# Moving the mask forming of the first two steps: four masks on VectorE in pairs 25 to 28, and the second step's masks in pairs 31 to 33

## The chip, the cores and the metric

The kernel runs on one core of a Trainium2 chip. The metric is the device time of one execution in microseconds: the median of three runs of the kernel before is 909.68 us (909.62 to 910.54). A profiled execution, from which all rows below come, took 911.06 us, of which the profile's span covers 909.3 us; 1.8 us lie around the span.

## The reference, cut to what matters

```
h   = maximum(layernorm(x), 0)                     # x: 8192 x 256 float32
mask = (adj > 0)                                   # adj: 8192 x 8192 int32, 0 or 1
agg  = mask @ h / maximum(sum(mask, axis=1), 1)
out  = relu(concat([h @ W_self + b_self, agg @ W_nb + b_nb]) @ W_comb + b_comb)
y    = x + out
```

The weights are folded ahead: every row of h is projected once, to an "own" part of 256 columns and a neighbour part z of 256 columns, and what is left is mask @ z, scaled by the row's degree, added to the own part.

## The kernel before, in words

There are two stages. The first works through the 32 pairs of row tiles (one tile of each half of x in a pair). TensorE turns a normalized pair (`turn`, 4 transposes, L549) and projects it (`project`, 12 matmuls of 512 columns, L567). For pair j and those around it, ScalarE, VectorE and GpSimd run a loop over j each:

- ScalarE: `high_of_h(j+1)` (L446) takes the turned pair out of PSUM, `norm` (L439) normalizes a tile of pair j+3, `evict(j-1)` (L455) takes the projection out of PSUM, `high_of_t(j-2)` (L461) writes the upper half of its float16 split.
- VectorE: `low_of_h(j+1)` (L685), a `norm` of pair j+3 for even j (L679), `stats_of(j+8)` up to pair 23 (L641), `low_of_t(j-3)` (L691).
- GpSimd: a `norm` of pair j+3 for odd j (L388), `combine(j-1)` (L395 and L397: the sums that the next stage needs), and at the ends of batches a power for the variances (L382).
- SyncE: `store_own(j)` (L316) when pair j is evicted, and loads.

So `turn(28)` waits for the norms of pair 28, one of them on GpSimd, and `turn(j)` in general for `low_of_h(j-2)`, whose PSUM bank it takes again; `evict(j)` waits for the stores and for `low_of_t(j-3)`, whose buffer it takes again.

The second stage is 64 steps. A step multiplies a 256 x 2048 piece of the mask with z, by Strassen's seven products of 16 matmuls each (L625, in the order M4, M3, M5, M2, M6, M7, M1). Its mask comes as four blocks A22, A11, A12, A21 of 128 x 2048 int32, 1 MiB each, loaded by SyncE into four places of `stage` (L308). VectorE forms A22 and A11 straight into operand places (`form`, L704), ScalarE forms A12 and A21 into `plain` (`form`, L469), and VectorE makes the other five operands in three instructions (`difference`, L719, L722, L725). A load of step i into a place waits until the block of step i-1 there was formed. M4 and M3 need A22 and A11 alone; M5 and M6 need the first difference, M2 and M7 the second, M1 the third.

The first step's loads, masks and differences lie inside the first stage, at loop indices that the tables at L78 to L86 give; "pair j" below means loop index j of the engine's loop. Step numbers are counted from 0 in the code (`form(0, ...)` is the first step). After the last pair, SyncE waits until every own part has been stored, and then issues `load_again` (L321, L322: x and the own part of a pair of rows for the end of the step pair) and the blocks. Every engine takes its instructions in the order in which they stand.

At the end of two steps ScalarE copies products out (`copy_low_a` L520, `copy_low_b` L524), VectorE merges them (`merge_a` L735), and M4, M3, M5 and M2 of the next two steps wait for `merge_a`, since they start PSUM banks anew. In ScalarE's order `copy_low_a(1)`, of the third and fourth step, stands behind the masks A12 and A21 of the fifth and sixth step.

Of the kernel before, what the change touches and what calls it, by code (L numbers as in the profile page):

```python
# [10 lines left out]
U8 = mybir.dt.uint8  # L11
ALU = mybir.AluOpType
# [64 lines left out]

FORM_STEPS_S = {20: A12, 23: A21}  # L78
FORM_STEPS_V = {19: A22, 21: A11}
DIFFERENCE_STEPS = {29: 0, 30: 1, 31: 2}  # L80

NEXT_STEPS_V = {25: A22, 28: A11}

X_AHEAD = 14
LOAD_STEPS = {10: A22, 11: A11, 13: A12, 15: A21}
NEXT_LOADS = {20: (1, A22), 22: (1, A11), 23: (1, A12), 25: (1, A21), 27: (2, A22), 29: (2, A11)}  # L86

# [17 lines left out]
def graph_layer(nc, x, adj, w_self_t, w_nb_t, w_comb, b_cols_in, b_comb, out):  # L105
# [6 lines left out]
    with ExitStack() as ctx:  # L112
# [3 lines left out]
        def sem(name):  # L116
            return ctx.enter_context(nc.semaphore(name))
# [153 lines left out]
        formed_v = sem("formed_v")  # L271
        formed_s = sem("formed_s")
        operand_ready = sem("operand_ready")
        product_done = sem("product_done")
# [23 lines left out]
        def _(sp):  # L298
# [3 lines left out]
            def load_block(i, b):  # L302
                if i > 0:
                    if b in (A22, A11):
                        sp.wait_ge(formed_v, 2 * (i - 1) + 1 + (b == A11))
                    else:
                        sp.wait_ge(formed_s, 2 * (i - 1) + 1 + (b == A21))
                sp.dma_start(stage[:, b, :], adj[i * 4 + b, :, :]).then_inc(stage_full[b], DONE)  # L308
# [44 lines left out]
            load_again(0)  # L353
            load_block(2, A12)
            load_block(2, A21)
            load_step(3)
# [78 lines left out]
        def _(act):  # L435
# [63 lines left out]
            for j in range(PAIRS + 2):  # L499
# [7 lines left out]
                if j >= 2:  # L507
                    high_of_t(j - 2)
                if j in FORM_STEPS_S:
                    form(0, FORM_STEPS_S[j])  # L510

# [13 lines left out]

            form_both(1)
            form_both(2)
# [107 lines left out]
        def _(dve):  # L635
# [62 lines left out]
            def form(i, b):  # L698
# [3 lines left out]
                if i >= 2:  # L702
                    dve.wait_ge(product_done, 7 * (i - 2) + ORDER.index(n) + 1)
                dve.tensor_scalar(operand(i, o).bitcast(U8), stage[:, b, :], 0.0, float(MINUS_ONE_BYTE),  # L704
                                  ALU.is_gt, ALU.mult).then_inc(formed_v, 1)

            def difference(i, which):

# [5 lines left out]
                if which == 0:  # L714
                    if i >= 2:
                        dve.wait_ge(product_done, 7 * (i - 1))
                    dve.wait_ge(formed_v, 2 * (i + 1))
                    dve.wait_ge(formed_s, 2 * (i + 1))
                    dve.tensor_tensor(slots[i % 2][:, 0:2, :], plain[:, i % 2, :, :], twice(a11), ALU.bitwise_xor  # L719
# [117 lines left out]
            for j in range(PAIRS + 3):  # L837
# [12 lines left out]
                if j in FORM_STEPS_V:  # L850
                    form(0, FORM_STEPS_V[j])
                if j in NEXT_STEPS_V:
                    form(1, NEXT_STEPS_V[j])
                if j in DIFFERENCE_STEPS:
                    difference(0, DIFFERENCE_STEPS[j])

# [61 lines left out]
```

## Time and profile before

| | |
|---|---|
| median of 3 runs | 909.68 us |
| the profiled execution | 911.06 us, span 909.3 us |
| TensorE, matmul | 895.4 us busy (98% of the span) |
| VectorE | 641.4 us (71%) |
| ScalarE | 380.2 us (42%) |
| GpSimd | 93.7 us (10%), all in the first stage |
| granted clock of TensorE | 1.00 through all slices of the page but the last |
| DMA | 312.77 MB, 344 GB/s over the span |

The shares of busy time are means over both stages. In the first stage, up to 117 us, all four computing engines are busy; in the second, TensorE is busy nearly without a gap. The chain that ended last, which the page gives, covers only the few instructions behind the last matmul. So it is TensorE's idle time, one stretch at a time, that says where a change can act.

### The profile page before, as it was taken

The numbers are of one execution on the slowest core, as the hardware profiler recorded it, in microseconds if no ns is written. First come the engines' busy times: TensorE is split into PE (matmuls) and PEld (weight loads), VectorE is DVE, ScalarE is ACT, GpSimd is POOL, SyncE is SP. The second block draws the span as 40 slices with busy tenths as digits, with TensorE's granted clock in tenths as the row PEclk, the third lists the DMA queues.
The fourth block names the chain that finished last, engine by engine and source line by source line (L and its number), as shares of the span: only waits on it lengthen the run. The fifth ranks groups of instructions, "written<-read, shape, count | busy, mean of one in ns | idle before, by whom it ended". The sixth has DMA issues, their size and how long they took to land. (4 is left out here: it accounts for less than half of the span.)

```text
span 909.3 us, 18514 instructions
## 1 busy us (share of the span) xinstructions
PE 895.4 (98%) x7726; PEld 756.3 (83%) x7726; DVE 641.4 (71%) x1235; ACT 380.2 (42%) x326; POOL 93.7 (10%) x122
## 2 busy tenths in 40 slices
PE   8999899999999999999999999999999999999997
PEld 5555488888888888888888888888888888888886
DVE  5999866777766666667776767666666677667663
ACT  3999853333333333333333333333333333333320
POOL 3888830000000000000000000000000000000000
PEclk9999999999999999999999999999999999999999
DMA  6586779999999999999999999999999999999950
GB/s 214 174 284 236 264 249 407 399 407 406 372 373 374 391 380 383 375 364 374 368 375 380 365 368 371 386 377 389 377 376 371 377 375 366 371 376 371 372 209 13
DMA packets 61363, 312.77 MB, mean 344 GB/s; under 512 B 6880, under 2 KB 8032, under 8 KB 28512
## 3 DMA queue, kind: packets, MB, share of 16 engines
q1 hardware_dynamic: 60736, 311.06, 87.8%
q8 instruction: 61, 1.00, 0.4%
q10 hardware_dynamic: 544, 0.52, 0.2%
q14 instruction: 22, 0.18, 0.1%
HBM read 294.78 MB, written 16.78 MB: 343 GB/s over the span
## 5 line engine op out<-in xcount | busy, mean ns | idle before, releaser
L625 PE MATMUL banks<-t,operands 128*128 128x257 f16 x7168 | 786.2, 272 | 0.6 <-DVE work L735 0.6
L625 PEld LDWEIGHTS banks<-t,operands 128*128 128x128 fp8e4 x7168 | 695.3, 97 | 91.7 <-issue 0.9
L469 ACT ACTIVATE plain<-stage,few 128x2048 uint8<-128x2048 int32 x128 | 256.1, 2002 | 335.4 <-DMA stage<-in_adj_dram 335.4
L704 DVE TENSOR_SCALAR operands<-stage 128x2048 uint8<-128x2048 int32 x128 | 156.5, 1229 | 35.3 <-DMA stage<-in_adj_dram 35.2
L735 DVE TENSOR_TENSOR work<-banks,work 128x512 f32<-128x512 f32 x32 | 22.1, 691 | 151.9 <-ACT work L520 151.9
L719 DVE TENSOR_TENSOR operands<-plain,operands 128x1024 uint32<-128x1024 uint32 x64 | 78.4, 1226 | 51.4 <-PE banks L625 48.4
L567 PE MATMUL banks<-t,xh 128*128 128x512 f16 x384 | 87.6, 379 | 1.0 <-DVE xh L685 1.0
L722 DVE TENSOR_TENSOR operands<-plain,operands 128x1024 uint32<-128x1024 uint32 x64 | 78.2, 1222 | 0.0
L567 PEld LDWEIGHTS banks<-t,xh 128*128 128x128 f16 x384 | 37.5, 98 | 40.1 <-DVE xh L685 1.2
L520 ACT ACTIVATE work<-banks 128x516 f32<-128x516 f32 x32 | 19.2, 600 | 76.9 <-PE banks L625 76.9
L524 ACT ACTIVATE work<-banks 128x256 f32<-128x256 f32 x32 | 12.3, 383 | 85.3 <-PE banks L625 85.3
L725 DVE SCALAR_TENSOR_TENSOR operands<-operands 128x512 uint32<-128x512 uint32 x64 | 44.0, 688 | 0.0
L685 DVE SCALAR_TENSOR_TENSOR xh<-banks,xh 128x512 f16<-128x512 f32 x32 | 21.9, 684 | 5.8 <-ACT xh L446 5.8
L691 DVE TENSOR_TENSOR t<-operands,t 128x896 f16<-128x896 f32 x22 | 24.5, 1115 | 1.7 <-ACT t L461 1.6
L641 DVE BATCH_NORM_STATS2 few<-t 128x6 f32<-128x256 f32 x60 | 21.9, 411 | 4.4 <-DMA t<-in_x_dram 4.4
L455 ACT ACTIVATE operands<-banks 128x1024 f32<-128x1024 f32 x22 | 22.5, 1024 | 5.7 <-DVE t L691 3.0
L549 PEld LDWEIGHTS banks<-ident,t 128*128 128x128 f32 x120 | 14.3, 141 | 12.3 <-ACT t L439 4.2
L397 POOL TENSOR_TENSOR operands<-operands 128x256 f32<-128x256 f32 x22 | 23.8, 1082 | 1.7
L549 PE MATMUL banks<-ident,t 128*128 128x128 f32 x120 | 18.3, 275 | 4.8 <-DVE xh L685 1.8
L461 ACT ACTIVATE t<-operands 128x896 f16<-128x896 f32 x22 | 20.9, 948 | 3.1 <-POOL operands L397 3.1
L439 ACT ACTIVATE t<-t,few 128x256 f32<-128x256 f32 x30 | 17.8, 601 | 9.9 <-DVE few L673 9.9
L762 DVE SCALAR_TENSOR_TENSOR own<-own,c_row 128x512 f32<-128x512 f32 x32 | 21.9, 683 | 0.0
(65 smaller groups left out, 363.7 us busy)
## 6 DMA issues: line engine op xcount, KB each, us to landing
stage<-in_adj_dram SPq DMA_DIRECT2D x256, 1024.0 KB, 9.2
xh<-in_x_dram SPq DMA_DIRECT2D x32, 256.0 KB, 8.7
own<-out_dram SPq DMA_DIRECT2D x32, 256.0 KB, 9.8
out_dram<-xh SPq DMA_DIRECT2D x32, 256.0 KB, 5.8
t<-in_x_dram SPq DMA_DIRECT2D x30, 256.0 KB, 4.4
out_dram<-operands SPq DMA_DIRECT2D x22, 256.0 KB, 2.8
out_dram<-work SPq DMA_DIRECT2D x10, 256.0 KB, 2.9
plain<-in_x_dram SPq DMA_DIRECT2D x2, 256.0 KB, 6.4
```

Of the source, the lines that this page charges most:

```text
L397: pool.tensor_tensor(z[:, 5:7, :], z[:, 0:4:3, :], z[:, 4:5, :].to_broadcast([P, 2, P]), ALU.add).then_inc(combined, 1)
L455: act.activation(kept[j % RING][:, 0:4 * D].rearrange("p (a t w) -> p t a w", a=2, t=2), pair_ps[j % RING][:, :, :].rearrange("p t (a w) - ...
L469: act.activation(plain[:, i % 2, b - A12, :].bitcast(U8), stage[:, b, :], ACT.Sigmoid, bias=steep, scale=STEEP, saturate=False).then_inc(f ...
L549: mm = pe.transpose(turn_ps[j % 2][:, at:at + P], x_tile(j, t)[:, half * P:(half + 1) * P], ident[:, :])
L567: mm = pe.matmul(pair_ps[j % RING][:, t, :].rearrange("p (a n) -> p a n", a=2), h_t[:, j % RING, i, t, half, :], w12[:, w, half, :].rearra ...
L625: mm = pe.matmul(banks[:, n, 0:width], bytes_of[:, k, :], t16[:, KQ * h + k, SLOT[n], 0:width], start=(h == 0 and k == 0), stop=(h == 1 an ...
L691: dve.tensor_tensor(t16[:, j, :, P:D], kept_z(j), t16[:, j, :, 0:P], ALU.subtract).then_inc(t_low, 1)
L704: dve.tensor_scalar(operand(i, o).bitcast(U8), stage[:, b, :], 0.0, float(MINUS_ONE_BYTE), ALU.is_gt, ALU.mult).then_inc(formed_v, 1)
L719: dve.tensor_tensor(slots[i % 2][:, 0:2, :], plain[:, i % 2, :, :], twice(a11), ALU.bitwise_xor).then_inc(operand_ready, 1)
L722: dve.tensor_tensor(slots[i % 2][:, 2:4, :], plain[:, i % 2, :, :], twice(a22), ALU.bitwise_xor).then_inc(operand_ready, 1)
L725: dve.scalar_tensor_tensor(operand(i, O1), a22, SIGN_OFF, a11, ALU.bitwise_and, ALU.bitwise_xor).then_inc(operand_ready, 1)
L735: dve.tensor_tensor(prod_a[:, :, 0:P], banks[:, M2:M2 + 4, 0:P], prod_a[:, :, 0:P], ALU.add).then_inc(merged_a, 1)
```

## The change

- The first step's four masks are all formed by VectorE, one in each of the pairs 25 (A22), 26 (A11), 27 (A12) and 28 (A21). Before, VectorE formed A22 in pair 19 and A11 in 21, and ScalarE A12 in 20 and A21 in 23. A new function `form_plain` writes A12 and A21 to `plain` with a new semaphore `formed_p`.
- The first step's differences move from pairs 29, 30 and 31 to pairs 31 (the first) and 32 (the second and third).
- The second step's masks: ScalarE's move from behind the loop into pairs 31 (A12) and 32 (A21), VectorE's from pairs 25 and 28 to pair 33 (both).
- SyncE loads the second step's blocks in pairs 26 to 29, not 20 to 25. The third step's A22 and A11, which were loaded in pairs 27 and 29, are loaded behind `load_again(0)` with the step's other two.

```
-FORM_STEPS_S = {20: A12, 23: A21}
+FORM_STEPS_V = {25: A22, 26: A11}
...
+            def form_plain(b):
+
+                dve.wait_ge(stage_full[b], DONE)
+                dve.tensor_scalar(plain[:, 0, b - A12, :].bitcast(U8), stage[:, b, :], 0.0, 1.0,
+                                  ALU.is_gt, ALU.mult).then_inc(formed_p, 1)
...
             load_again(0)
-            load_block(2, A12)
-            load_block(2, A21)
+            load_step(2)
             load_step(3)
...
-                if j in FORM_STEPS_S:
-                    form(0, FORM_STEPS_S[j])
+                if j in NEXT_STEPS_S:
+                    form(1, NEXT_STEPS_S[j])
...
-            form_both(1)
             form_both(2)
...
+                for b in NEXT_STEPS_V.get(j, ()):
+                    form(1, b)
+                if j in PLAIN_STEPS_V:
+                    form_plain(PLAIN_STEPS_V[j])
+                for which in DIFFERENCE_STEPS.get(j, ()):
+                    difference(0, which)
```

VectorE from the end of pair 25's work to pair 28's, before (L685 `low_of_h`, L679 `norm`, L691 `low_of_t`, L704 the masks of the second step):

```order
L704 TENSOR_SCALAR operands<-stage 128x2048 [waits stage_full0]
L685 SCALAR_TENSOR_TENSOR xh<-banks,xh 128x512 [waits h_high]
L679 TENSOR_SCALAR t<-t,few 128x256 [waits shift_ready]
L691 TENSOR_TENSOR t<-work,t 128x7x128 [waits t_high]
L685 SCALAR_TENSOR_TENSOR xh<-banks,xh 128x512 [waits h_high]
L691 TENSOR_TENSOR t<-operands,t 128x7x128 [waits t_high]
L685 SCALAR_TENSOR_TENSOR xh<-banks,xh 128x512 [waits h_high]
L679 TENSOR_SCALAR plain<-plain,few 128x256 [waits shift_ready]
L691 TENSOR_TENSOR t<-operands,t 128x7x128 [waits t_high]
L704 TENSOR_SCALAR operands<-stage 128x2048 [waits stage_full1]
```

The same stretch after (L687, L681 and L693 are the same three functions, two lines further down; L706 is `form`, L712 `form_plain`):

```order
L706 TENSOR_SCALAR operands<-stage 128x2048 [waits stage_full0]
L687 SCALAR_TENSOR_TENSOR xh<-banks,xh 128x512 [waits h_high]
L681 TENSOR_SCALAR t<-t,few 128x256 [waits shift_ready]
L693 TENSOR_TENSOR t<-work,t 128x7x128 [waits t_high]
L706 TENSOR_SCALAR operands<-stage 128x2048 [waits stage_full1]
L687 SCALAR_TENSOR_TENSOR xh<-banks,xh 128x512 [waits h_high]
L693 TENSOR_TENSOR t<-operands,t 128x7x128 [waits t_high]
L712 TENSOR_SCALAR plain<-stage 128x2048 [waits stage_full2]
L687 SCALAR_TENSOR_TENSOR xh<-banks,xh 128x512 [waits h_high]
L681 TENSOR_SCALAR plain<-plain,few 128x256 [waits shift_ready]
L693 TENSOR_TENSOR t<-operands,t 128x7x128 [waits t_high]
L712 TENSOR_SCALAR plain<-stage 128x2048 [waits stage_full3]
```

A mask stands in each of the four pairs where it stood in the first and the last; each comes straight behind a `low_of_t`.

ScalarE at the end of the first stage, before (L455 `evict`, L461 `high_of_t`, L469 the masks of the second step, whose waits name `h_turned`, and of the third):

```order
L455 ACTIVATE operands<-banks 128x2x2x256 [waits combined,t_low,own_stored0,projected]
L461 ACTIVATE t<-work 128x7x128 [waits combined]
L455 ACTIVATE operands<-banks 128x2x2x256 [waits combined,t_low,own_stored1,projected]
L461 ACTIVATE t<-operands 128x7x128 [waits combined] x2
L469 ACTIVATE plain<-stage,few 128x2048 [waits h_turned,stage_full2]
L469 ACTIVATE plain<-stage,few 128x2048 [waits h_turned,stage_full3]
```

After (L458 `evict`, L464 `high_of_t`, L472 the masks):

```order
L458 ACTIVATE operands<-banks 128x2x2x256 [waits combined,t_low,own_stored0,projected]
L464 ACTIVATE t<-work 128x7x128 [waits combined]
L472 ACTIVATE plain<-stage,few 128x2048 [waits h_turned,stage_full2]
L458 ACTIVATE operands<-banks 128x2x2x256 [waits combined,t_low,own_stored1,projected]
L464 ACTIVATE t<-operands 128x7x128 [waits combined]
L472 ACTIVATE plain<-stage,few 128x2048 [waits h_turned,stage_full3]
L464 ACTIVATE t<-operands 128x7x128 [waits combined]
```

The first of the two masks stands ahead of the last pair's `evict`, the second ahead of the last `high_of_t`; both wait for a load.

SyncE from pair 27 on, before (L316 the stores of own parts, L308 the blocks, L321 and L322 `load_again`):

```order
L308 DMA stage<-in_adj_dram 128x2048 [waits formed_v]
L316 DMA out_dram<-operands 128x512 [waits evicted]
L316 DMA out_dram<-work 128x512 [waits evicted]
L308 DMA stage<-in_adj_dram 128x2048 [waits formed_v]
L316 DMA out_dram<-operands 128x512 [waits evicted] x2
L321 DMA xh<-in_x_dram 128x512 [waits own_stored1,own_stored2,own_stored0,projected]
L322 DMA own<-out_dram 128x512
L308 DMA stage<-in_adj_dram 128x2048 [waits formed_s] x4
```

After (L320, L312, L325 and L326 in the same sense; the first two blocks are the second step's A12 and A21):

```order
L312 DMA stage<-in_adj_dram 128x2048 [waits formed_p]
L320 DMA out_dram<-work 128x512 [waits evicted]
L312 DMA stage<-in_adj_dram 128x2048 [waits formed_p]
L320 DMA out_dram<-operands 128x512 [waits evicted] x2
L325 DMA xh<-in_x_dram 128x512 [waits own_stored1,own_stored2,own_stored0,projected]
L326 DMA own<-out_dram 128x512
L312 DMA stage<-in_adj_dram 128x2048 [waits formed_s] x2
L312 DMA stage<-in_adj_dram 128x2048 [waits formed_v] x2
L312 DMA stage<-in_adj_dram 128x2048 [waits formed_s] x2
```

Two blocks of the third step, those that wait for `formed_v`, have come from ahead of `load_again` to behind it.

## Rows read from the trace of the kernel before

**Rows 1.** Page, costliest groups: busy us, mean ns | idle us before them, releaser.

```profile
L625 PE MATMUL banks<-t,operands 128*128 128x257 f16 x7168 | 786.2, 272 | 0.6 <-DVE work L735 0.6
...
L704 DVE TENSOR_SCALAR operands<-stage 128x2048 uint8<-128x2048 int32 x128 | 156.5, 1229 | 35.3 <-DMA stage<-in_adj_dram 35.2
...
L685 DVE SCALAR_TENSOR_TENSOR xh<-banks,xh 128x512 f16<-128x512 f32 x32 | 21.9, 684 | 5.8 <-ACT xh L446 5.8
L691 DVE TENSOR_TENSOR t<-operands,t 128x896 f16<-128x896 f32 x22 | 24.5, 1115 | 1.7 <-ACT t L461 1.6
...
L397 POOL TENSOR_TENSOR operands<-operands 128x256 f32<-128x256 f32 x22 | 23.8, 1082 | 1.7
```

**Rows 2.** Timeline of TensorE: start us, length us, instruction, [idle us before it <-releaser].

```profile
82.01 2.75 PE L567 MATMUL banks<-t,xh 128*128 128x512 f16 x12
...
85.04 2.75 PE L567 MATMUL banks<-t,xh 128*128 128x512 f16 x12
...
88.48 2.75 PE L567 MATMUL banks<-t,xh 128*128 128x512 f16 x12
...
95.07 0.63 PE L549 MATMUL banks<-ident,t 128*128 128x128 f32 x4 [0.81 <-DVE t L679]
95.53 2.75 PE L567 MATMUL banks<-t,xh 128*128 128x512 f16 x12
100.11 0.63 PE L549 MATMUL banks<-ident,t 128*128 128x128 f32 x4 [1.82 <-DVE xh L685]
100.57 2.75 PE L567 MATMUL banks<-t,xh 128*128 128x512 f16 x12
...
117.42 49.28 PE L625 MATMUL banks<-t,operands 128*128 128x257 f16 x448
167.34 52.91 PE L625 MATMUL banks<-t,operands 128*128 128x257 f16 x481 [0.64 <-DVE work L735]
```

**Rows 3.** Timeline of ScalarE, pairs 23 and 24.

```profile
91.44 1.99 ACT L469 ACTIVATE plain<-stage,few 128x2048 uint8<-128x2048 int32 x1
93.34 0.59 ACT L446 ACTIVATE xh<-banks 128x512 f16<-128x512 f32 x1
```

**Rows 4.** Timeline of GpSimd: the norms of pairs 20 and 28, and a sum of combine.

```profile
70.72 1.49 POOL L388 TENSOR_SCALAR t<-t,few 128x256 f32<-128x256 f32 x1
...
77.39 1.54 POOL L397 TENSOR_TENSOR operands<-operands 128x256 f32<-128x256 f32 x1
...
97.31 2.54 POOL L388 TENSOR_SCALAR t<-t,few 128x256 f32<-128x256 f32 x1
```

**Rows 5.** Timeline of VectorE: two masks of the first stage.

```profile
78.26 1.75 DVE L704 TENSOR_SCALAR operands<-stage 128x2048 uint8<-128x2048 int32 x1
...
98.29 1.22 DVE L704 TENSOR_SCALAR operands<-stage 128x2048 uint8<-128x2048 int32 x1
```

**Rows 6.** Timeline of ScalarE: the last evict, masks of steps 3, 5 and 6, copy_low_a(1).

```profile
117.62 1.02 ACT L455 ACTIVATE operands<-banks 128x1024 f32<-128x1024 f32 x1 [0.41 <-PE banks L567]
...
129.19 2.00 ACT L469 ACTIVATE plain<-stage,few 128x2048 uint8<-128x2048 int32 x1 [3.00 <-DMA stage<-in_adj_dram]
...
150.13 2.00 ACT L469 ACTIVATE plain<-stage,few 128x2048 uint8<-128x2048 int32 x1 [7.99 <-DMA stage<-in_adj_dram]
...
163.99 2.00 ACT L469 ACTIVATE plain<-stage,few 128x2048 uint8<-128x2048 int32 x1 [0.48 <-DMA stage<-in_adj_dram]
165.89 0.58 ACT L520 ACTIVATE work<-banks 128x516 f32<-128x516 f32 x1
```

**Rows 7.** Timeline of SyncE's queue behind the last pair: load_again(0), then the blocks.

```profile
121.22 0.34 SPq L321 DMA_DIRECT2D xh<-in_x_dram  x1
...
124.32 12.08 SPq L308 DMA_DIRECT2D stage<-in_adj_dram  x6
```

**Rows 8.** Windows: from:to, length, busy us of PE, PEld, DVE, ACT, POOL, PEclk, DMA share, GB/s.

```profile
122.50:137.50 15.00, 15.00 (x139) 13.27 (x137) 8.53 (x8) 8.24 (x6) 0.00 (x0) 1.00 0.76 261
137.50:165.00 27.50, 27.50 (x253) 24.36 (x251) 17.78 (x34) 11.23 (x8) 0.00 (x0) 1.00 1.02 419
```

More of the change, by code:

```diff
@@ L75 @@
 A22, A11, A12, A21 = range(4)
-FORM_STEPS_S = {20: A12, 23: A21}
-FORM_STEPS_V = {19: A22, 21: A11}
-DIFFERENCE_STEPS = {29: 0, 30: 1, 31: 2}
-NEXT_STEPS_V = {25: A22, 28: A11}
+FORM_STEPS_V = {25: A22, 26: A11}
+PLAIN_STEPS_V = {27: A12, 28: A21}
+DIFFERENCE_STEPS = {31: (0,), 32: (1, 2)}
+NEXT_STEPS_V = {33: (A22, A11)}
+NEXT_STEPS_S = {31: A12, 32: A21}
 X_AHEAD = 14
 LOAD_STEPS = {10: A22, 11: A11, 13: A12, 15: A21}
-NEXT_LOADS = {20: (1, A22), 22: (1, A11), 23: (1, A12), 25: (1, A21), 27: (2, A22), 29: (2, A11)}
+NEXT_LOADS = {26: (1, A22), 27: (1, A11), 28: (1, A12), 29: (1, A21)}
 TURNS_AFTER = {1: (2, 3), 2: (4,), 3: (5,), 4: (6, 7)}
@@ L272, in graph_layer @@
         formed_s = sem("formed_s")
+        formed_p = sem("formed_p")
         operand_ready = sem("operand_ready")
@@ L305, in load_block @@
                         sp.wait_ge(formed_v, 2 * (i - 1) + 1 + (b == A11))
+                    elif i == 1:
+                        sp.wait_ge(formed_p, 1 + (b == A21))
                     else:
-                        sp.wait_ge(formed_s, 2 * (i - 1) + 1 + (b == A21))
+                        sp.wait_ge(formed_s, 2 * (i - 2) + 1 + (b == A21))
                 sp.dma_start(stage[:, b, :], adj[i * 4 + b, :, :]).then_inc(stage_full[b], DONE)
@@ L717, in difference @@
                     dve.wait_ge(formed_v, 2 * (i + 1))
-                    dve.wait_ge(formed_s, 2 * (i + 1))
+                    if i == 0:
+                        dve.wait_ge(formed_p, 2)
+                    else:
+                        dve.wait_ge(formed_s, 2 * i)
                     dve.tensor_tensor(slots[i % 2][:, 0:2, :], plain[:, i % 2, :, :], twice(a11), ALU.bitwise_xor
@@ L851, in _ @@
                     form(0, FORM_STEPS_V[j])
[L852 to L855, printed above, removed]
+                for b in NEXT_STEPS_V.get(j, ()):
[4 more added lines that the diff above has]
+                    difference(0, which)
             for n in range(RING):
```

## The prediction, written before the changed kernel ran

> **What bounds the kernel now.** I read the page's groups first. The second stage is TensorE's: 7168 matmuls, 786 of the span's 909 us, with 0.6 us of idle time in all [rows 1]. A step of 112 matmuls lasts 49.28 / 4 = 12.32 us [rows 2]. So nothing that VectorE, ScalarE or the DMA do there counts, unless it makes TensorE wait, and there is one such place, the 0.64 us before 167.34. The other place is the first stage, read next in TensorE's own timeline. A pair takes 85.04 - 82.01 = 3.03 us when nothing waits. From pair 21 (82.01) to pair 26 (100.57) lie five pairs and 18.56 us, 3.41 more than 5 x 3.03: 0.41 ahead of pair 23, 0.99 around the turn at 95.07, 2.01 around the turn at 100.11 [rows 2]. These 3.41 and 0.64 us are all that the change can reach for the better.
>
> **Where the 3.41 us come from.** The turn at 95.07 waited for a VectorE norm, which stands behind `low_of_h(25)`, which waited for ScalarE's `high_of_h(25)` at 93.34; and that started when the mask of 91.44 had ended [rows 2, 3]. The 0.41 ahead of pair 23 has a mask of VectorE in pair 21 in front of its norm. Both causes go with the masks. The turn at 100.11 is put down to `low_of_h` by the row, but turn 28 needs only `low_of_h(26)`, which was long done. The other thing it needs is GpSimd's norm of pair 28, which ended at 97.31 + 2.54 = 99.85, 0.26 us earlier [rows 2, 4]. That norm was long, 2.54 us against 1.49 for the norm of pair 20 at the same place eight pairs earlier [rows 4], because VectorE's `low_of_t` and then the mask of 98.29 ran beside it [rows 5].
>
> **VectorE and GpSimd hold each other up.** The mask at 78.26 took 1.75 us, the one at 98.29 took 1.22, the mean of 128 is 1.23 [rows 1, 5]; the sum of `combine` that ended at 78.93, inside the longer mask, had waited since 77.39 [rows 4]. So whichever is running goes on to its end and the other waits; at 78.3 GpSimd got its turn between two VectorE instructions, at 98.3 it did not. The Trainium skill (SBUF — State Buffer, section "SBUF: two separate sides") has this as an exclusive lock on a shared port pair, held for a whole instruction, for which the loser blocks fully. The 0.53 us extra here agrees with that, and it speaks against putting four masks into four neighbouring pairs that GpSimd needs too.
>
> **What the change does to the first stage.** Without ScalarE's masks (1.99 us each) and with VectorE's first one only in pair 25, all of the 3.41 us go at first. New waits come in their place, both at GpSimd.
> - Pair 28's norm. At pair 20's place it ran from 70.72 to 72.21 [rows 4]; eight undelayed pairs later (24.24 us) that is 94.96 to 96.45. It is wanted at 85.04 + 4 x 3.03 - 0.46 = 96.70, and with the 0.26 from norm to turn that is just in time. But VectorE's mask of pair 25 now stands there: nothing if GpSimd gets in first, 2.54 - 1.49 = 1.05 us if not. I take 0.6.
> - Pair 30's norm, wanted 6.06 us after pair 28's turn. In between GpSimd has two combines of two sums each and the norm itself. Free, a sum costs under its mean of 1.08 [rows 1] and nothing is late. Each behind one VectorE instruction, a `low_of_t` or one of the new masks, the larger sum takes 1.54 [rows 4], the smaller some 1.2 (my estimate, for half the elements), the norm 1.49: 2 x 2.74 + 1.49 = 7.0, or 0.9 late. If it is shut out twice more, as once at 98.3, it is 3 us late. I take 0.8.
>
> VectorE itself has just the time: `low_of_h`, `low_of_t` and a mask are 0.68 + 1.12 + 1.23 = 3.03 us by their means [rows 1], as much as a pair lasts, the statistics are over by pair 24, and the loop order leaves a pair's time between a `low_of_h` and the turn that needs it. So the second stage starts 3.4 - 1.4 = 2.0 us earlier; bounds are 3.4 (nothing new) and -0.6 (4 us of new waits).
>
> **What it does to the start of the second stage.** Call its first matmul S (117.42 before). ScalarE's mask now stands ahead of the last `evict`, 1.99 us of which 0.41 are idle today [rows 6]; so the last store, and `load_again(0)` behind it, come 1.5 us later than 121.22 - 117.42 = 3.8, at S + 5.3. The mask's block is loaded among stores, 1.25 MiB a pair, at 2.64 us a MiB (below) 3.3 us against 3.03, so ScalarE may find it up to 0.8 late; I take 0.3, S + 5.6. The first two steps bear this: `evict` of the last pair is wanted by M1 at S + 10.6, the last `low_of_t` at S + 12.3, the second step's differences at S + 15.8, and all fall 3 us or more earlier. The two blocks moved behind `load_again` are what costs. Today the DMA engines are 0.76 busy from 122.5 to 137.5 and full, at 419 GB/s, from 137.5 to 165 [rows 8]. The end of that run is what TensorE waits for: the sixth step's A21 lands at 163.99, its mask ends at 165.9, only then does ScalarE copy out the fourth step's products (165.89), VectorE merges, and the fifth step starts 0.64 late at 167.34 [rows 2, 6]. So an earlier S alone gives nothing there: the loads must be earlier too.
>
> After the change those loads, in order: the third step's first block, issued 0.8 us after `load_again(0)`, lands 4.9 us later as today (124.32 to 129.19 [rows 6, 7]), or 1.3 more as half a MiB is just ahead of it; I take 5.5. Then 13.75 MiB: three blocks of the third step, four of the fourth, half a MiB of `load_again(1)`, four of the fifth, a quarter MiB of a store, two of the sixth. From 150.13 to 163.99 the DMA took 13.86 us for 5.25 MiB, 2.64 each [rows 6]: 36.3 us. That is S + 5.6 + 0.8 + 5.5 + 36.3 = S + 48.2, against 163.99 - 117.42 = S + 46.6 today: 1.6 us later against S. The best case is S + 5.3 + 0.8 + 4.9 and 2.50 us a MiB from the 419 GB/s: S + 45.4, or -1.2. The worst is 0.8 late at the mask's block and 1.3 at the first: +2.8. TensorE's wait before the fifth step grows from 0.64 to 2.2 us.
>
> **The sum.** -3.4 + 1.4 + 1.6 = -0.4 us. Behind the fifth step nothing changes: no idle time follows in the 481 matmuls after 167.34, and loads and TensorE have moved by the same time. VectorE's other two masks (2 x 1.23) and the moved differences lie in TensorE's 12.3 us of the first step and beside ScalarE's last work; if that cover went, their first user, M5 at S + 3.5, would wait for up to 1.2. The profiled execution took 909.3 in the span and 1.8 around it, 1.4 more than the median; the difference carries over: 909.68 - 0.4 = 909.3 us.
>
> **Rivals.**
> - *GpSimd shut out (slower).* The two norms wait as at 98.3, and the combines too: 3.7 us of new waits, more than all that goes, and since evicts follow, the loads are 2.4 later against S: 909.68 - 3.4 + 3.7 + 2.4 = 912.4. It decides from 3.6 us of new waits on. For it: the 2.54 row. Against it: the 1.75 row, where GpSimd got in, and that VectorE waits too once `combine` is late, which frees GpSimd. Chance 0.16.
> - *The loads don't hold the fifth step (faster).* If they come at least 0.64 earlier against S, which the best case above allows, all of the first stage's gain stays and the 0.64 too: 909.68 - 2.0 - 0.64 = 907.0. For it: 419 GB/s over 27.5 us. Against it: the 2.64 us a MiB of landings in the same stretch. Chance 0.23.
> - *The masks are not what delays the third wait.* GpSimd's power for the last batch and its memsets also stand ahead of pair 28's norm; if they hold it by themselves, only 0.41 and 0.99 go and 0.7 come back at pair 30: 909.68 - 0.7 + 1.6 = 910.6, no change that can be told. Chance 0.12.
> - *Forecast:* 909.3, with 0.49, own range 907.9 to 911.0.
>
> A measurement of this kernel tells a change from none at about 0.2%, 1.8 us. Faster: 0.23 and 0.03 of the forecast's. Slower: 0.16 and 0.02. No change: the rest, 0.56. The range takes in the middle of the second rival and most of the first: 906.9 to 912.1.
>
> **What the changed profile would show.** No idle TensorE at the turns of pairs 25 and 27; a short one at pair 28's or 30's turn, released by GpSimd's L391 (the norm). Norms and sums of 1.2 to 1.6 us there; 2.5 would be the first rival. The first step at 115.4 or so. `load_again(0)` some 5.6 us behind it; full DMA engines from 8 to 48 us behind it; a wait of about 2.2 us before the fifth step, released by `merge_a`, with the sixth step's A21 landing at S + 48. No wait there would mean the second rival. A wait at the third step, or in the first step at M5, would prove my cover wrong.

## The result: slower, and where the time went

The changed kernel takes 914.07 us (median of six runs, 911.96 to 915.75) against 909.93 (909.62 to 910.54) for the kernel before beside it: a ratio of 1.0042, interval 1.0032 to 1.0053. By the medians that is 4.1 us slower, and outside the predicted range of 906.9 to 912.1. The profiled execution took 913.19 us, its span 911.4.

The group of the second stage's matmuls on the page of the changed kernel (busy us, mean ns | idle us before them, releaser):

```profile
L627 PE MATMUL banks<-t,operands 128*128 128x257 f16 x7168 | 787.9, 273 | 2.9 <-DVE work L746 2.9
```

Against [rows 1] the idle time before these matmuls has grown from 0.6 to 2.9 us, and the matmuls themselves are 1.7 us longer. The wait shows in TensorE's timeline of the changed kernel (columns as in [rows 2]), the longer matmuls in its clock further down:

```profile
93.53 2.75 PE L569 MATMUL banks<-t,xh 128*128 128x512 f16 x12
97.16 0.63 PE L551 MATMUL banks<-ident,t 128*128 128x128 f32 x4 [0.87 <-DVE xh L687]
97.62 2.75 PE L569 MATMUL banks<-t,xh 128*128 128x512 f16 x12
...
103.99 0.63 PE L551 MATMUL banks<-ident,plain 128*128 128x128 f32 x4 [0.59 <-DVE xh L687]
104.45 2.75 PE L569 MATMUL banks<-t,xh 128*128 128x512 f16 x12
...
115.25 24.72 PE L627 MATMUL banks<-t,operands 128*128 128x257 f16 x224
142.91 97.33 PE L627 MATMUL banks<-t,operands 128*128 128x257 f16 x871 [2.94 <-DVE work L746]
```

Of the waits of [rows 2], the one ahead of pair 23 and the one at turn 27 are gone; the one at turn 28, just ahead of pair 26, is 97.62 - 93.53 - 3.03 = 1.06 us instead of 2.01; and 0.77 us are new at turn 30 (104.45 - 100.65 - 3.03). The second stage starts at 115.25 instead of 117.42. The wait of 0.64 us before the fifth step is gone too. The new one is before the third step: two steps of 12.32 us end at 139.9, and its first matmul comes at 142.91.

What the third step waited for, first on VectorE (the last mask of the third step, the last of its differences, and `merge_a(0)` at L746):

```profile
137.88 1.23 DVE L706 TENSOR_SCALAR operands<-stage 128x2048 uint8<-128x2048 int32 x1 [1.25 <-DMA stage<-in_adj_dram]
...
141.48 0.69 DVE L736 SCALAR_TENSOR_TENSOR operands<-operands 128x512 uint32<-128x512 uint32 x1
142.08 0.69 DVE L746 TENSOR_TENSOR work<-banks,work 128x512 f32<-128x512 f32 x1
```

In VectorE's order `merge_a(0)` stands behind the third step's masks and differences. What it merges had been copied out long before (ScalarE's L523 below, 134.81 + 0.58). But the last mask waited for its block, so `merge_a(0)` ran at 142.08, and TensorE 0.83 us later. The loads, on SyncE (`load_again(0)` and the blocks) and on ScalarE (the first mask of the second step, the first of the third, `copy_low_a(0)`, and the second of the sixth):

```profile
121.64 0.34 SPq L325 DMA_DIRECT2D xh<-in_x_dram  x1
...
122.50 1.89 SPq L312 DMA_DIRECT2D stage<-in_adj_dram  x4
```

```profile
115.89 2.00 ACT L472 ACTIVATE plain<-stage,few 128x2048 uint8<-128x2048 int32 x1 [1.17 <-DMA stage<-in_adj_dram]
...
130.24 2.00 ACT L472 ACTIVATE plain<-stage,few 128x2048 uint8<-128x2048 int32 x1 [7.82 <-DMA stage<-in_adj_dram]
...
134.81 0.58 ACT L523 ACTIVATE work<-banks 128x516 f32<-128x516 f32 x1
...
165.34 2.00 ACT L472 ACTIVATE plain<-stage,few 128x2048 uint8<-128x2048 int32 x1 [0.43 <-DMA stage<-in_adj_dram]
```

`load_again(0)` went out 6.4 us after the second stage's start (115.25), and the third step's first block landed 15.0 us after it, 7.7 after its issue; before, in [rows 6, 7], 3.8, 11.8 and 4.9. The DMA windows say why there was so much left to load. Pairs 21 to 28, the kernel before and then the changed one (from:to, length, GpSimd's busy us, PEclk, DMA share, GB/s):

```profile
80.00:102.50 22.50, 20.19 (x22) 1.00 0.64 225
```

```profile
80.00:102.50 22.50, 20.73 (x23) 1.00 0.22 83
```

That is 225 - 83 = 142 GB/s less over 22.5 us, 3.2 MB or three blocks of 1 MiB. One of the three is made up in the next 15 us, again before and then changed:

```profile
102.50:117.50 15.00, 11.53 (x11) 1.00 0.73 260
```

```profile
102.50:117.50 15.00, 11.09 (x15) 1.00 0.87 325
```

(325 - 260) GB/s x 15 us are 1.0 MB. So two blocks are missing when the second stage starts, and they come later. The second stage's start in the changed kernel (columns as in [rows 8]):

```profile
122.50:130.00 7.50, 7.50 (x71) 6.66 (x69) 4.82 (x5) 0.00 (x0) 0.00 (x0) 1.00 0.88 296
130.00:137.50 7.50, 7.50 (x71) 6.63 (x69) 1.23 (x1) 4.49 (x3) 0.00 (x0) 1.00 1.02 424
137.50:165.00 27.50, 24.56 (x210) 20.87 (x209) 21.27 (x36) 10.28 (x6) 0.00 (x0) 0.94 1.01 419
```

From 130 on the DMA is at 419 to 424 GB/s, with nothing to spare, where the kernel before still had 0.24 of it free until 137.5 [rows 8]. The Trainium skill (HBM Reference, section "Specifications (TRN2)") gives about 425 GB/s for one core that streams alone, bounded by its 16 DMA engines; the 424 here agree.

The last column but two is the granted clock: 0.94 in the last window. In stretches of 1 us, TensorE alone, changed kernel (from:to, length, PE busy, granted clock, DMA share, GB/s):

```profile
142.00:143.00 1.00, 0.09 (x1) 0.97 1.03 434
143.00:144.00 1.00, 1.00 (x6) 0.50 1.07 451
144.00:145.00 1.00, 1.00 (x6) 0.50 0.95 397
145.00:146.00 1.00, 1.00 (x7) 0.50 0.97 387
146.00:147.00 1.00, 1.00 (x10) 0.82 1.04 412
147.00:148.00 1.00, 1.00 (x12) 1.00 1.14 442
```

Right behind the wait TensorE has 1.2 instead of 2.4 GHz for 3.4 us, and the rows count 6 matmuls a us instead of 12 (those that reach over the edge of a row stand in both): half of 3.4, 1.7 us, are lost. They are the 1.7 by which the matmuls are longer.

### The profile page after: what moved, and what is told of

It is laid out like the page before. It is cut to its first block and busy times, and to the rows that moved or that the text cites. A ratio compares the mean times of both kernels' runs of the same rounds, so it can differ in the third digit from the quotient of the medians.

```text
span 911.4 us, 18514 instructions
## 1 busy us (share of the span) xinstructions
PE 896.4 (98%) x7726; PEld 757.0 (83%) x7726; DVE 641.7 (70%) x1237; ACT 376.6 (41%) x324; POOL 91.9 (10%) x122
## 5 line engine op out<-in xcount | busy, mean ns | idle before, releaser
L472 ACT ACTIVATE plain<-stage,few 128x2048 uint8<-128x2048 int32 x126 | 252.3, 2002 | 328.6 <-DMA stage<-in_adj_dram 326.9
L706 DVE TENSOR_SCALAR operands<-stage 128x2048 uint8<-128x2048 int32 x128 | 155.3, 1225 | 28.6 <-DMA stage<-in_adj_dram 28.6
L746 DVE TENSOR_TENSOR work<-banks,work 128x512 f32<-128x512 f32 x32 | 22.1, 691 | 152.2 <-ACT work L523 152.2
L523 ACT ACTIVATE work<-banks 128x516 f32<-128x516 f32 x32 | 19.2, 600 | 89.7 <-PE banks L627 89.7
L693 DVE TENSOR_TENSOR t<-operands,t 128x896 f16<-128x896 f32 x22 | 25.2, 1145 | 2.3 <-ACT t L464 2.3
L458 ACT ACTIVATE operands<-banks 128x1024 f32<-128x1024 f32 x22 | 22.5, 1021 | 4.5 <-DVE t L693 2.4
L687 DVE SCALAR_TENSOR_TENSOR xh<-banks,xh 128x512 f16<-128x512 f32 x32 | 21.9, 683 | 3.2 <-ACT xh L449 3.2
L464 ACT ACTIVATE t<-operands 128x896 f16<-128x896 f32 x22 | 20.8, 946 | 1.8 <-POOL operands L400 1.7
```

The lines of the kernel that those rows point to most:

```text
L458: act.activation(kept[j % RING][:, 0:4 * D].rearrange("p (a t w) -> p t a w", a=2, t=2), pair_ps[j % RING][:, :, :].rearrange("p t (a w) - ...
L472: act.activation(plain[:, i % 2, b - A12, :].bitcast(U8), stage[:, b, :], ACT.Sigmoid, bias=steep, scale=STEEP, saturate=False).then_inc(f ...
L693: dve.tensor_tensor(t16[:, j, :, P:D], kept_z(j), t16[:, j, :, 0:P], ALU.subtract).then_inc(t_low, 1)
L746: dve.tensor_tensor(prod_a[:, :, 0:P], banks[:, M2:M2 + 4, 0:P], prod_a[:, :, 0:P], ALU.add).then_inc(merged_a, 1)
```

## The experiments

The ratios are to runs of the kernel before on the same chip (medians 910.02 for e1 to e4, 910.37 for e5 to e8, 910.14 for e9 to e12). Rows in this section are of TensorE's timeline unless said otherwise.

**e1_loads_back: the changed kernel, with the third step's A22 and A11 loaded ahead of `load_again(0)` again.**

```
-NEXT_STEPS_V = {33: (A22, A11)}
+NEXT_STEPS_V = {30: (A22,), 31: (A11,)}
...
-NEXT_LOADS = {26: (1, A22), 27: (1, A11), 28: (1, A12), 29: (1, A21)}
+NEXT_LOADS = {26: (1, A22), 27: (1, A11), 28: (1, A12), 29: (1, A21), 30: (2, A22), 31: (2, A11)}
...
-            load_step(2)
+            load_block(2, A12)
+            load_block(2, A21)
```

> The changed kernel, with the third step's A22 and A11 loaded ahead of load_again again (for that VectorE forms the second step's A22 and A11 in pairs 30 and 31, not 33). Theory (the two late blocks are the cause: they make the third step's differences late, merge_a stands behind them, TensorE waits 2.9 us and then runs at half clock for 3.4 us): no wait at the third step, no half-clock stretch, second stage still starts near 115.3, at most 1 us of wait at the fifth step; 906.5 to 908.5 us, and the runs agree again within 1 us. Rival (the masks' new places in the first stage are the cause, or the DMA is as late whatever the order): a wait of 2 us or more at the third or fifth step stays, with the half clock behind it; 911 us or more.

Measured 915.26, ratio 1.0057 (1.0045 to 1.0069). The theory fell. The waits, before the third and the fifth step, and SyncE's `load_again(0)`:

```profile
141.96 7.20 PE L628 MATMUL banks<-t,operands 128*128 128x257 f16 x64 [1.85 <-DVE work L747]
...
170.17 738.63 PE L628 MATMUL banks<-t,operands 128*128 128x257 f16 x6720 [2.91 <-DVE work L747]
```

```profile
124.36 0.33 SPq L325 DMA_DIRECT2D xh<-in_x_dram  x1
```

`load_again(0)` now went out at 124.36 instead of 121.64: putting two blocks in front of the queue pushes back what is behind them, and part of the lateness only moved to the fifth step. But what was left to load is not the whole of it, as the DMA had room in between (window as above, e1):

```profile
125.00:137.50 12.50, 0.00 (x0) 1.00 0.69 231
```

In the changed kernel it is 0.98 busy there. From 125.7 to 135.7 SyncE issued no block in e1: next in its order is the fourth step's A12, whose place is free only when ScalarE has formed the third step's A12 (133.69 + 2.00), while the places of A22 and A11 were free from 130.1 on. How much of the 2.91 us the later queue makes and how much its order, this run does not separate.

**e2_orders and e3_merge_first: the changed kernel with other orders.** e3 moves `merge_a(0)` on VectorE ahead of the third step's masks; e2 does that and moves ScalarE's `copy_low_a(1)`, (2) and (3) one mask pair forward.

```
             differences(1)
+            merge_a(0)
             form(2, A22)
...
-                copy_low_a(r)
+                if r not in (1, 2, 3):
+                    copy_low_a(r)
...
                         form_both(i)
+                    if i == 2 * r + 4 and r + 1 in (1, 2, 3):
+                        copy_low_a(r + 1)
```

> The changed kernel with all of its loads and masks as they are; only two orders are changed: VectorE's merge_a(0) stands ahead of the third step's masks and differences, and ScalarE's copy_low_a(1), (2) and (3) stand one step's masks earlier. Theory (it is the engines' order that hands the late loads on to TensorE): differences of the third step still end near 142, but M5 needs the first of them only at 143.4, so no wait at the third and none at the fifth step; clock whole; 906 to 908 us. Rival (TensorE truly lacks the loads): a wait of 2 us or more shows at M5 of the third step or in the fifth, 911 us or more.

> As before, but only merge_a(0) is moved ahead, ScalarE's order stays. Theory: the wait leaves the third step and comes back at the fifth, where copy_low_a(1) still stands behind the sixth step's A21, which lands near 165.3; fifth step ready by its operands at 164.6, started near 168.7, a wait of 4 us and the half clock behind that; 912 to 914 us, little gained. Rival (the third step's wait is the whole loss): 906 to 908 us.

e2 measured 910.39, ratio 1.0014 (1.0003 to 1.0025); e3 912.87, ratio 1.0032 (1.002 to 1.0044). e2 first, then e3:

```profile
115.64 31.77 PE L630 MATMUL banks<-t,operands 128*128 128x257 f16 x288
148.18 92.02 PE L630 MATMUL banks<-t,operands 128*128 128x256 f16 x838 [0.78 <-DVE work L767]
```

```profile
149.29 17.68 PE L627 MATMUL banks<-t,operands 128*128 128x256 f16 x160 [1.80 <-DVE work L764]
168.54 736.96 PE L627 MATMUL banks<-t,operands 128*128 128x257 f16 x6720 [1.56 <-DVE work L746]
```

With `merge_a(0)` out of the way, TensorE runs into the third step without a stop, so it was indeed held by that order. In e3 the wait moves on: 1.80 us at the third step's M6, which needs the merge of the other products (L764), and that stands behind the fourth step's A22, which waited for its block until 145.88; and 1.56 before the fifth step, where `copy_low_a(1)` still stands behind the sixth step's mask. I had expected one wait of 4 us there, with half clock; the time came within my 912 to 914 by two smaller ones, without it. With ScalarE's order changed too, 0.78 is left, at M6 again, behind the fourth step's A22 at 144.76. So by the medians the two orders give back 3.7 of the 4.1 us (by the ratios, in which e2's long runs count, 0.0028 of 0.0042), though the loads are nearly as late as before. My expectation for e2 was 2.4 us too low: it counted on a gain against a median that has no 0.64 us wait in it (e8), and four of e2's twelve runs, 912.5 to 914.65, had a mean clock of 0.995 to 0.998, for which its profile (clock whole, 909.77) shows no cause.

**e4_loads_late: the kernel before, with only the third step's A22 and A11 loaded late.**

```
-NEXT_LOADS = {20: (1, A22), 22: (1, A11), 23: (1, A12), 25: (1, A21), 27: (2, A22), 29: (2, A11)}
+NEXT_LOADS = {20: (1, A22), 22: (1, A11), 23: (1, A12), 25: (1, A21)}
...
-            load_block(2, A12)
-            load_block(2, A21)
+            load_step(2)
```

> The kernel before, all masks and differences in their old places, with only the third step's A22 and A11 loaded behind load_again(0). Theory: the two blocks land near 134 and 137, merge_a(0) ends near 142, which TensorE wants at 142.1: under 0.5 us of wait at the third step, and about 1 us at the fifth, not 0.6; clock whole; 910 to 911 us. So the late loads cost little by themselves while the second stage starts at 117.4. Rival (the two late loads alone make the loss): a wait of 2 us or more and a half-clock stretch; 913 us or more.

Measured 911.78, ratio 1.002 (1.0012 to 1.0029), with 1.95 us before the third step:

```profile
144.13 24.72 PE L624 MATMUL banks<-t,operands 128*128 128x257 f16 x224 [1.95 <-DVE work L734]
```

I had expected under 0.5 there. Two late blocks alone, with the masks where they were, make the wait and cost 1.8 us. In the profiled run no half clock followed it.

**e5_early_v and e6_late_s: who forms, and when, taken apart.** e5 has VectorE form all four masks, but in the old pairs, with the old loads. e6 has the new places and loads, but ScalarE forms A12 and A21, in pairs 27 and 28. Their tables, e5's first:

```
+FORM_STEPS_V = {19: A22, 21: A11}
+PLAIN_STEPS_V = {20: A12, 23: A21}
+DIFFERENCE_STEPS = {29: (0,), 30: (1,), 31: (2,)}
+NEXT_STEPS_V = {25: (A22,), 28: (A11,)}
...
```

```
+FORM_STEPS_V = {25: A22, 26: A11}
+FORM_STEPS_S = {27: A12, 28: A21}
+DIFFERENCE_STEPS = {31: (0,), 32: (1, 2)}
+NEXT_STEPS_V = {33: (A22, A11)}
+NEXT_STEPS_S = {31: A12, 32: A21}
...
```

> Who forms the masks, without when: VectorE forms all four of the first step's masks, but in the old pairs 19, 20, 21 and 23; loads, differences and the second step's masks as in the kernel before. Theory (the loss comes from when the places of stage are freed, not from which engine forms): the loads run as in the kernel before, no wait at the third step and some 0.6 us at the fifth; ScalarE's delay ahead of pairs 27 and 28 is gone, a wait behind VectorE's extra masks among the statistics of up to 1 us in its place; second stage from 116 to 117.5; 908.5 to 910.5 us. Rival (VectorE's four masks and GpSimd hold each other up and make the loss): second stage later than 118, 912 us or more.

> When, without who: the first step's masks in pairs 25 to 28 and everything else as in the changed kernel, but A12 and A21 (pairs 27 and 28) formed by ScalarE as before. Theory (lateness of the loads): the wait of 2 to 4 us at the third step is there as in the changed kernel, with a half-clock stretch behind it where it is near 3 us; ScalarE's masks in pairs 27 and 28 delay the last projections by up to 2 us more; 912 to 916 us. Rival (VectorE forming four is the cause): no such wait, 909 to 911 us.

e5 measured 910.84, ratio 1.0012 (1.0 to 1.0023), 0.3 over what I had given as its upper end; e6 916.0, ratio 1.0057 (1.0044 to 1.007). e5, then e6:

```profile
116.44 786.08 PE L629 MATMUL banks<-t,operands 128*128 128x257 f16 x7168
```

```profile
146.34 763.53 PE L626 MATMUL banks<-t,operands 128*128 128x257 f16 x6944 [5.37 <-DVE work L736]
```

In e5 the whole second stage runs unbroken. In e6 the third step waits 5.37 us, and the granted clock is 0.5 for 6.83 us around the end of the wait. The DMA in e5 and then e6 (from:to, length, PEclk, DMA share, GB/s):

```profile
80.00:102.50 22.50, 1.00 0.60 213
```

```profile
80.00:102.50 22.50, 1.00 0.22 83
```

So the slowdown belongs to the late places and the late loads, not to the engine: with the late places VectorE is the better choice (914.07 against 916.0). e5's profiled run, 909.63, is 0.6 below e8's; four of its twelve runs took 912.2 to 915.1 at clocks of 0.996 to 0.998, and these stay unexplained, as in e2.

**e7_late_8: the kernel before, with nothing but a late `merge_a(0)`.** Eight repeats of the third step's last difference stand ahead of it.

```
+        padded = sem("padded")
...
                 else:
+                    for n in range(8 if i == 2 else 0):
+                        dve.scalar_tensor_tensor(operand(i, O1), a22, SIGN_OFF, a11, ALU.bitwise_and, ALU.bitwise_xor
+                                                 ).then_inc(padded, 1)
+                        dve.wait_ge(padded, n + 1)
                     dve.scalar_tensor_tensor(operand(i, O1), a22, SIGN_OFF, a11, ALU.bitwise_and, ALU.bitwise_xor
                                              ).then_inc(operand_ready, 1)
```

> The kernel before with nothing moved; VectorE only repeats an instruction of the third step's last difference eight times (some 0.75 us each, same result), so that merge_a(0) comes some 6 us later: a wait of 2.5 to 3.5 us ahead of the third step, made on purpose. Theory (a wait of that length costs more than itself, since TensorE then runs at half clock for 3.4 us): fifth step has no wait of its own any more, so +2.9 for the wait, -0.6, +1.7 for the clock: 913 to 915 us, with a stretch at granted clock 0.5 right behind the wait and runs that differ by 2 us or more. Rival (the half clock in the changed kernel comes from something else): clock whole, 912.0 to 912.8 us.

Measured 912.71, ratio 1.0027 (1.0016 to 1.0038). The wait and, in windows of TensorE as above, the clock of the profiled run, 913.93:

```profile
143.99 763.19 PE L626 MATMUL banks<-t,operands 128*128 128x257 f16 x6944 [2.24 <-DVE work L740]
```

```profile
144.00:145.00 1.00, 1.00 (x6) 0.62 1.12 438
145.00:146.00 1.00, 1.00 (x7) 0.50 1.10 467
...
147.00:148.00 1.00, 1.00 (x8) 0.68 1.01 418
148.00:149.00 1.00, 1.00 (x12) 1.00 0.99 401
```

A late `merge_a(0)` by itself makes the wait, and half clock follows it in this execution, with loads and masks untouched. Four of the six runs, 912.11 to 912.82, had a mean clock of 0.999 or 1.000, and are some 2 us over the 910.37 beside them, as the wait is long; two at 0.997 and 0.998 took 913.72 and 913.93. So, if the mean clocks are read that way (only one execution was traced), this wait brings the half clock in some executions only, and costs about 1.4 us more in those. It came out under my 913 to 915 because I took the half clock for certain.

**e8_before_again and e12_after_again: both kernels profiled once more,** without an edit, in other executions.

> The kernel before once more, for a second profiled execution: the first took 911.06 us where the median of its runs is 910.0. Theory (the first profile had a wait that most executions lack, the 2.0 us at pair 28's norm, where GpSimd was shut out once): second stage starts near 116.4 and the time is near 910.0. Rival (a profiled execution has 1 us more elsewhere): second stage at 117.4 again, or the time near 910 with it.

> The changed kernel once more, for a second profiled execution: its runs spread from 912.0 to 915.8 with mean clocks of 0.999 to 0.995. Theory (the spread is the half-clock stretches behind the third step's wait): the wait is 2.5 to 3.5 us again, and the time lies above or below the first profile's 913.2 by half the length of the half-clock stretches. Rival: the wait itself varies by 2 us or more.

e8 took 910.20 us (span 908.4), e12 913.58 (911.8). e8, then e12:

```profile
99.87 0.63 PE L549 MATMUL banks<-ident,t 128*128 128x128 f32 x4 [1.82 <-DVE xh L685]
...
117.19 786.24 PE L625 MATMUL banks<-t,operands 128*128 128x257 f16 x7168
```

```profile
143.34 763.15 PE L627 MATMUL banks<-t,operands 128*128 128x257 f16 x6944 [2.54 <-DVE work L746]
```

I had thought that pair 28's wait might be missing in an execution at the median; it is there, 1.82 again. What is missing is the 0.64 before the fifth step: the second stage is unbroken. That wait, on which the base of the sum and its 1.6 us stood, was in one execution and not in the other. In e12 the changed kernel starts its third step at 143.34, with 2.54 us of waiting and 3.41 us of half clock behind it, though its second stage started 0.83 later than in the first profile: the third step comes 0.43 later, as much as its last block (138.31 against 137.88), so the loads, not the start, set that time.

**e9_norms: the changed kernel, with GpSimd's norms of pairs 28 and 30 on ScalarE.**

```
-    return (0,)
+    return (0, 1) if j in (28, 30) else (0,)
...
-    return () if j < 3 or j % 2 else (1,)
+    return () if j < 3 or j % 2 or j in (28, 30) else (1,)
```

> The changed kernel; ScalarE, not GpSimd, normalizes the second tiles of pairs 28 and 30. Theory (the two waits of 0.9 and 0.6 us at those turns are GpSimd's norms, held up by VectorE's masks; and the loads, not the start of the second stage, decide when the third step starts): both waits go or fall under 0.3 each, the second stage starts near 113.7, the third step still near 142 to 143, so its wait grows to some 4 us, with half clock behind it; 913 to 916 us, no gain. Rival (the turns wait for low_of_h, as the rows say): both waits stay, start near 115.3. Second rival (an earlier start is a gain by itself): 911 to 912.5 us.

Measured 914.23, ratio 1.004 (1.0026 to 1.0054).

```profile
114.38 24.72 PE L627 MATMUL banks<-t,operands 128*128 128x257 f16 x224
144.09 763.93 PE L627 MATMUL banks<-t,operands 128*128 128x257 f16 x6944 [4.98 <-DVE work L746]
```

Both waits at the turns are gone, so GpSimd's norms made them. The second stage starts 0.87 us earlier, and the time is the same within the intervals: all of it is lost again before the third step, where the wait is 4.98. A gain in the first stage is worth nothing as long as the loads hold the third step.

**e10_mixed and e11_mixed_norms: three masks on VectorE, spread, with the loads early again.** ScalarE keeps A12 in pair 20; both orders of e2 are in. e11 adds e9's edit.

```
+FORM_STEPS_V = {19: A22, 24: A11}
+PLAIN_STEPS_S = {20: A12}
+PLAIN_STEPS_V = {26: A21}
+DIFFERENCE_STEPS = {30: (0,), 31: (1, 2)}
...
+NEXT_STEPS_V = {28: (A22,), 29: (A11,)}
...
+NEXT_LOADS = {20: (1, A22), 22: (1, A12), 25: (1, A11), 27: (1, A21), 29: (2, A22), 30: (2, A11)}
...
```

> A kernel of its own: places freed early, waits of TensorE taken away. The first step's A22 by VectorE in pair 19, A12 by ScalarE in 20, A11 and A21 by VectorE in 24 and 26; the second step's A22 and A11 in 28 and 29; loads of the second step in pairs 20, 22, 25 and 27, the third step's A22 and A11 in 29 and 30; differences in 30 and 31; and both orders of the second experiment. Theory: second stage from 114.5 to 116, no wait in the second stage, clock whole; 906.5 to 908.5 us. Rival (loads freed in pairs 24 to 29 are still too late): a wait of over 1 us at the third step, 910 us or more.

> The kernel of its own with, in addition, the second tiles of pairs 28 and 30 normalized by ScalarE. Theory: what is left of the waits at turns 28 and 30 goes; 0.3 to 1.5 us below the one without it. Rival (ScalarE has no room, its 0.5 us each time comes back as a later high_of_h): no gain, or slower by up to 1 us.

e10 measured 908.8, ratio 0.9983 (0.9974 to 0.9992), 0.3 over what I had given as its upper end; e11 907.62, ratio 0.9972 (0.9962 to 0.9982), 1.2 us below e10, as expected. e10, then e11:

```profile
98.56 0.63 PE L563 MATMUL banks<-ident,t 128*128 128x128 f32 x4 [1.75 <-POOL t L394]
...
115.87 786.08 PE L639 MATMUL banks<-t,operands 128*128 128x257 f16 x7168
```

```profile
98.24 0.63 PE L563 MATMUL banks<-ident,t 128*128 128x128 f32 x4 [0.22 <-DVE xh L699]
...
115.56 786.09 PE L639 MATMUL banks<-t,operands 128*128 128x257 f16 x7168
```

The second stage is unbroken in both, and what the first stage gains reaches the end. Loads and orders changed together here, so these runs do not say which of them it needs. The third step's differences end at 142.5 in e10, no earlier than in e2; the fourth step's A22 is formed at 143.25 without a wait for its block, and e2's 0.78 at M6 is gone. The DMA moves 182 and 179 GB/s from 80 to 102.5 us, less than the kernel before, but has caught up with it by 121.5, a mean of 235 GB/s in all three, where the changed kernel has 218. Moving the norms off GpSimd takes pair 28's wait from 1.75 to 0.22. e11 is 2.5 us faster than the kernel before and, by the ratios, 6.4 faster than the changed one.

Its profiled run, 908.54, is 0.9 above its median and shows one more thing, in a window of TensorE as above:

```profile
12.00:13.00 1.00, 1.00 (x4) 0.50 1.06 395
```

From 11.4 to 14.8 us, in the weights' products at the very start, the granted clock is 0.5, where TensorE had waited 0.45, 0.64 and 1.04 us in the 5 us ahead. The other profiles have whole clock there. So an execution can have a half-clock stretch that has nothing to do with the changed places, and a low mean clock alone does not say where it lay.

## Why the prediction was wrong, step by step

**The first stage: right in size, nearly right in its parts.** From pair 21 to the second stage's start the changed kernel takes 33.82 us instead of 35.41, 1.6 less; with what the execution had gained before pair 21 the start is 2.17 earlier, against 2.0 forecast. That the start came so close is in part luck: 0.58 of the 2.17 lie ahead of pair 21, and by e8 and e12 it is 1.1. The new waits are 1.06 and 0.77 where I took 0.6 and 0.8. Both are GpSimd's norms, as the prediction had it, though their rows name `low_of_h` again: turns 97.16 and 103.99 come 0.26 us behind the ends of these two rows of GpSimd in the changed kernel, and e9, which moves them, takes both waits away.

```profile
94.45 2.45 POOL L391 TENSOR_SCALAR t<-t,few 128x256 f32<-128x256 f32 x1
...
101.25 2.48 POOL L391 TENSOR_SCALAR plain<-plain,few 128x256 f32<-128x256 f32 x1
```

They lasted 2.45 and 2.48, as the 2.54 of [rows 4], not 1.2 to 1.6: GpSimd was shut out at both, as in the first rival, but not at the combines. These lengths agree with the exclusive lock that the Trainium skill describes (SBUF — State Buffer, section "SBUF: two separate sides").

**The loads: the step that failed.** "That an earlier S alone gives nothing" was right (e9), and so was the reason, the loads. The term that failed is the +1.6: the loads were followed to the wrong wait, the fifth step's, and the third step's was put at nothing. Two things in it were off.
- Their offset from the second stage's start S. The first block of the third step was put at S + 11.9 and landed at S + 15.0: `load_again(0)` 0.8 later than taken (ScalarE waited 1.17 us for the block of the mask at 115.89, where 0.3 was taken), the block 7.7 us behind its issue instead of 5.5. Counted from `load_again(0)` instead, the two traces nearly agree: before, the block came 129.19 - 121.22 = 8.0 us behind it, issued after 3.1; in the changed kernel it comes 8.6 behind, issued after 0.9. In the twelve other profiles it is 6.9 to 9.3. What holds the block was not tested. The stream behind it was sized about right: 35.1 us from the first block to the sixth step's A21 (165.34), where I had 36.3.
- Where they bind. I followed them only to the fifth step, because there the trace before showed a wait. `merge_a(0)`, behind the third step's differences in VectorE's order, has to be done by S + 24.6. Carried on from the first block at three times 2.64 us, my own figures put the last block at S + 19.8, and from its mask's start to TensorE's the trace shows 142.91 - 137.88 = 5.0 us: S + 24.8, already 0.2 late; with the 8.0 us behind `load_again(0)` of [rows 6, 7] it is 1.9 late. The prediction worked out none of this, and named a wait at the third step only as what would prove it wrong. Measured, the last block came at S + 22.6 and the wait was 2.94. e4 and e7 make that wait, each by one edit of the kernel before; e2 takes it away with the loads as they are.

How much was moved was right: two blocks, those that I counted behind `load_again(0)`, are missing when the second stage starts, as one of the three that are missing at 102.5 has been made up by then. That late places and loads make the wait is shown by e4 and by e5 against e6.

**The clock: a term that was not there.** A wait of 2.94 us was priced at 2.94 us at most; it cost 1.7 more through the half clock behind it. The fastest of the six runs, 911.96, has a mean clock of 0.999, the slowest, 915.75, one of 0.995.

**The base of the sum.** The 0.64 us wait before the fifth step, and with it part of the 1.4 by which the profiled execution lay over the median, belonged to one execution: e8 has no such wait, and its 910.20 lie 0.2 under the median beside it. "The difference carries over" was wrong; and the fifth step, which I let lose 1.6 us, lost none: TensorE came to it 4.7 us late already, by 3.0 and 1.7.

The account in profiles, e8's span of 908.4 against 911.4: 1.94 earlier at the second stage, 3.0 lost before the third step, 1.7 by the half clock, 0.2 in the rest: +3.0. The 4.1 of the medians goes beyond that: three of the other five runs show a lower mean clock, 0.995 to 0.997 against 0.998, but which of their stretches were slow was not traced, and e11 shows that they need not lie in the second stage. None of the rivals was this: the slower one expected its loss at the turns.

## What to carry to other kernels

When work is moved later in a stage that has idle engines but precedes one that needs the DMA full, count the bytes that move with it: what a quiet stretch of the DMA leaves undone is lost for good if it isn't made up before the DMA is at its ceiling (here two blocks of three; e10 made all of it up). Follow a late load to every instruction queued behind its consumer, on that consumer's engine, and write down the margin of each against the time that it is wanted, also where the trace shows no wait yet. A wait that only one profiled execution shows is not a base for a sum; a second profile of the same kernel costs little and tells it.

## What the runs showed of the hardware that I had not expected

- Behind TensorE's waits of 2.24, 2.54, 2.91 and 2.94 us the profiles show granted clock 0.5 for about 3.4 us, around the ends of those of 4.98 and 5.37 for about 6.8 us; by the mean clocks, the 2.24 brought it in some executions and not in others; behind 1.56, 1.80, 1.85 and 1.95 the profiled runs show none. But e11 has 3.4 us of it at its start, among waits of at most 1.04 us.
- The third step's first block landed 7.7 us after its issue, the next ones some 2.5 us apart; from 122.5 to 130 the DMA engines were 0.88 busy but moved only 296 GB/s, against 424 right after. Over all profiles the first block comes 4.7 to 8.5 us behind its own issue, and 6.9 to 9.3 behind `load_again(0)`. Why was not separated.
- GpSimd's norm lasts 0.55 us where VectorE's statistics run beside it (at 75.23 in the changed kernel), 1.49 behind one `low_of_t`, and 2.45 to 2.54, in three places, behind a `low_of_t` and a mask [rows 4, 5].
- Some executions of e2 and e5 ran 2 to 5 us longer at a mean clock of 0.995 to 0.998, with no wait in the second stage of e5's profile and one of 0.78 in e2's. Neither profile shows a stretch at half clock; what started it in those executions stays open.
